# An adaLN transformer block on eight cores: the head rebuilt, from modulation columns to the first query and key

## The diff under test

The columns' products, which had one column of the moving operand, take the same column repeated 96 times (a broadcast operand), and the added filler transposes between them are gone. The warm-up has 48 transposes in place of 32. VectorE and GpSimd make only scale columns now, and VectorE accumulates them in PSUM. Each modulated block stays in its PSUM bank: ScalarE writes it there, copies the high part from it, and VectorE takes all four low parts from it; before, VectorE made the high parts and three low parts, and GpSimd one, from SBUF. GpSimd makes the high part of the first key's weights. The row of the attention gate is multiplied out behind unit 0 and no longer around the first query and key. The transposes go tile by tile as the normalised tiles come. The transfer of `c` is issued by ScalarE, and the first query's weights are loaded ahead of the second block of columns.

```diff
--- before.py
+++ after.py
@@ -34,19 +34,21 @@
 RSQRT_SEED = float(0x5F1FFFF9)
 RSQRT_A, RSQRT_B = 0.703952253, 2.38924456
 HALLEY = 0.375 * RSQRT_A
-WARM_UP = 32
+WARM_UP = 48
+SPREAD = 96
 HI, LO = 0, 1
 SHIFT, SCALE1 = 0, 1
 
 
-DVE_COLS = {2: 0, 3: 1}
-POOL_COL = (1, SCALE1)
+DVE_COLS = (2, 3)
+POOL_COL = 1
 
 ROW_GA, ROW_SB, ROW_CB, ROW_GB = range(4)
 GATE_A, GATE_B = 0, 1
 
 BANK_K, BANK_QV, BANK_E, BANK_SUM = 4, 5, 6, 7
 BANK_WIDE = 4
+BANK_PART = 4
 AHEAD = 4
 
 
@@ -130,7 +132,7 @@
         hid_hl = v_hl
         down = hF
         part, gate_sign = silu[:, 0, :], silu[:, 1, :]
-        cols_part = {k: gate_sign[:, n * 2 * P:(n + 1) * 2 * P] for n, k in enumerate(DVE_COLS)}
+        cols_part = {k: gate_sign[:, n * P:(n + 1) * P] for n, k in enumerate(DVE_COLS)}
         raw = w_int[:, :].rearrange("p (r n) -> p r n", r=RAW)
         staged = as_f32(w_int[:, :])
         cols_in = staged[:, 0:2 * KT * D].rearrange("p (k j a m) -> p k j a m", k=KT, j=KT, a=2)
@@ -157,6 +159,7 @@
         s_xT, s_hF, s_hhi = sem("s_xT"), sem("s_hF"), sem("s_hhi")
         s_hlo_dve, s_hlo_pool = sem("s_hlo_dve"), sem("s_hlo_pool")
         s_wqkhi, s_wqklo, s_wvhi, s_wvlo = sem("s_wqkhi"), sem("s_wqklo"), sem("s_wvhi"), sem("s_wvlo")
+        s_wkhi0 = sem("s_wkhi0")
         s_wogate, s_wohi, s_wolo = sem("s_wogate"), sem("s_wohi"), sem("s_wolo")
         s_q, s_k, s_v = sem("s_q"), sem("s_k"), sem("s_v")
         s_qhi, s_qlo, s_khi, s_klo = sem("s_qhi"), sem("s_qlo"), sem("s_khi"), sem("s_klo")
@@ -177,7 +180,7 @@
 
 
 
-        DVE_LO = [(1, 2, 3), (0, 3), (0, 2, 3)]
+        DVE_LO = [(0, 1, 2, 3), (0, 3), (0, 2, 3)]
         POOL_LO = [[k for k in range(KT) if k not in ks] for ks in DVE_LO]
 
         def item(which, k):
@@ -204,6 +207,10 @@
 
             return prob[:, j, :] if u == LAST else ps[j][:, :]
 
+        def bank_cols(k):
+
+            return 6 + k % 2
+
         def bank_v(h):
 
             return BANK_QV if h else BANK_E
@@ -249,12 +256,11 @@
             def load_row(r):
                 sp.dma_start(row_in[r][:, :, :], wmod_rows[r, :, :, :]).then_inc(d_row[r], 16)
 
-            sp.dma_start(cT[:, :], c).then_inc(d_c, 16)
             for t in range(ST):
                 sp.dma_start(res[:, t, :], x_v[t, :, :]).then_inc(d_x[t], 16)
             for k in range(KT):
                 sp.dma_start(cols_in[:, k, :, :, :], wmod_cols[k, :, :, :, :]).then_inc(d_cols[k], 16)
-                if k == 2:
+                if k == 0:
                     load_w0(0)
             load_w0(1)
             load_w0(2)
@@ -269,8 +275,6 @@
             load_wqk(2)
             load_wv(2)
             load_wqk(3)
-            sp.wait_ge(s_hlo_dve, len(DVE_LO[0]))
-            sp.wait_ge(s_hlo_pool, len(POOL_LO[0]))
             load_row(ROW_SB)
             for u in range(HEADS):
                 if u + 4 < HEADS:
@@ -328,7 +332,7 @@
 
             def split_wqk(h, parts=(0, 1)):
                 for a in parts:
-                    pool.wait_ge(s_wqkhi, 2 * h + a + 1)
+                    pool.wait_ge(s_wqkhi, 2 * h + 1)
                     split_part(h, a).then_inc(s_wqklo, 1)
 
             def split_wv(h):
@@ -358,18 +362,19 @@
                                        ALU.subtract).then_inc(s_hlo_pool, 1)
 
 
-            k, a = POOL_COL
-            pool.wait_ge(d_cols[k], 16)
+            pool.wait_ge(d_cols[POOL_COL], 16)
             pool.wait_ge(s_cs, 1)
-            pool.tensor_tensor(part.rearrange("p (j m) -> p j m", j=KT), cols_in[:, k, :, a, :],
+            pool.tensor_tensor(part.rearrange("p (j m) -> p j m", j=KT), cols_in[:, POOL_COL, :, SCALE1, :],
                                cS[:, :].unsqueeze(2).broadcast_to([P, KT, P]), ALU.mult).then_inc(s_colpool, 1)
             for n, half in enumerate((2 * P, P)):
                 pool.wait_ge(s_colpool, n + 1)
                 pool.tensor_tensor(part[:, 0:half], part[:, 0:half], part[:, half:2 * half], ALU.add).then_inc(s_colpool, 1)
 
             split_wqk(0, [0])
-            split_h(0, slice(0, S))
-            split_wqk(0, [1])
+            pool.wait_ge(d_w0[1], 16)
+            pool.tensor_copy(w_hl[:, 0, HI, D:2 * D], wqkv_raw[:, 0, 1, :, :].rearrange("p k n -> p (k n)")).then_inc(s_wkhi0, 1)
+            pool.wait_ge(s_wkhi0, 1)
+            split_part(0, 1).then_inc(s_wqklo, 1)
             split_wv(0)
             split_wqk(1)
             for u in range(LAST):
@@ -397,6 +402,7 @@
 
         @block.scalar
         def _(act):
+            act.dma_start(cT[:, :], c).then_inc(d_c, 16)
             act.preload_act_table(ACT.Silu)
             act.wait_ge(d_c, 16)
             act.activation(cS[:, :], cT[:, :], ACT.Silu).then_inc(s_cs, 1)
@@ -518,11 +524,12 @@
                            bias=xn_shift[:, :]).then_inc(s_xn_act, 1)
             w0_hi(0)
             for k in range(KT):
-                if k == 2:
-                    w0_hi(1)
                 act.wait_ge(s_xT, k + 1)
                 act.wait_ge(s_mod1, k + 1)
-                modulate(k, slice(0, S), ps[k][:, :], mod1[:, k, SHIFT:SHIFT + 1], mod1[:, k, SCALE1:SCALE1 + 1])
+                act.activation(ps[k][:, :], ps[k][:, :], ACT.Identity, scale=mod1[:, k, SCALE1:SCALE1 + 1],
+                               bias=mod1[:, k, SHIFT:SHIFT + 1]).then_inc(s_hF, 1)
+                act.wait_ge(s_hF, k + 1)
+                act.activation(hT_hl[:, HI, k, :], ps[k][:, :], ACT.Copy).then_inc(s_hhi, 1)
             w0_hi(2)
             wqk_hi(1)
             q_hi(0)
@@ -679,14 +686,13 @@
                 dve.wait_ge(s_e, n + 1)
                 dve.tensor_tensor(res[:, t, :], ps[bank][:, :], res[:, t, :], ALU.add).then_inc(s_acc, 1)
 
-            def row_part(r, first=0, end=KT):
-
-                if first == 0:
-                    dve.wait_ge(d_row[r], 16)
-                    if r:
-                        dve.wait_ge(s_row, r)
-                    dve.tensor_scalar(part, row_in[r][:, 0, :], cS[:, 0:1], None, ALU.mult).then_inc(s_part, 1)
-                for j in range(max(first, 1), end):
+            def row_part(r):
+
+                dve.wait_ge(d_row[r], 16)
+                if r:
+                    dve.wait_ge(s_row, r)
+                dve.tensor_scalar(part, row_in[r][:, 0, :], cS[:, 0:1], None, ALU.mult).then_inc(s_part, 1)
+                for j in range(1, KT):
                     dve.wait_ge(s_part, KT * r + j)
                     dve.scalar_tensor_tensor(part, row_in[r][:, j, :], cS[:, j:j + 1], part, ALU.mult, ALU.add).then_inc(s_part, 1)
 
@@ -718,23 +724,29 @@
                     dve.wait_ge(d_scale, 48)
                     dve.tensor_tensor(gate, gate, sd_row[:, :], ALU.mult).then_inc(s_rowdone, 1)
 
-            def col_part(k, between=()):
-
-                n, a = list(DVE_COLS).index(k), DVE_COLS[k]
+            def col_part(k, between=None):
+
+                n = DVE_COLS.index(k)
                 dve.wait_ge(d_cols[k], 16)
                 dve.wait_ge(s_cs, 1)
-                total = cols_part[k][:, a * P:2 * P]
-                cols = lambda j: cols_in[:, k, j, a:2, :].rearrange("p a m -> p (a m)")
+                total = ps[BANK_PART][:, n * P:(n + 1) * P]
+                cols = lambda j: cols_in[:, k, j, SCALE1, :]
                 dve.tensor_scalar(total, cols(0), cS[:, 0:1], None, ALU.mult).then_inc(s_colpart, 1)
+                if between:
+                    between()
                 for j in range(1, KT):
-                    if j <= len(between):
-                        between[j - 1]()
                     dve.wait_ge(s_colpart, KT * n + j)
-                    dve.scalar_tensor_tensor(total, cols(j), cS[:, j:j + 1], total, ALU.mult, ALU.add).then_inc(s_colpart, 1)
+                    dve.scalar_tensor_tensor(total if j < KT - 1 else cols_part[k], cols(j), cS[:, j:j + 1], total,
+                                             ALU.mult, ALU.add).then_inc(s_colpart, 1)
 
             def mod1_cols(k):
                 dve.wait_ge(s_cols, k + 1)
-                dve.tensor_tensor(mod1[:, k, :], ps[4 + k % 3][:, 0:2], shift_scale0[:, :], ALU.add).then_inc(s_mod1, 1)
+                dve.tensor_tensor(mod1[:, k, :], ps[bank_cols(k)][:, 0:2 * SPREAD:SPREAD], shift_scale0[:, :],
+                                  ALU.add).then_inc(s_mod1, 1)
+
+            def h_lo_first(k):
+                dve.wait_ge(s_hhi, k + 1)
+                dve.tensor_tensor(hT_hl[:, LO, k, :], ps[k][:, :], as_f32(hT_hl[:, HI, k, :]), ALU.subtract).then_inc(s_hlo_dve, 1)
 
             dve.wait_ge(s_const, 4)
             for t in range(ST):
@@ -749,18 +761,13 @@
             mod1_cols(0)
             col_part(2)
             mod1_cols(1)
-            h_hi(0, slice(0, S), 0)
-            col_part(3, [lambda: None, lambda: mod1_cols(2)])
-            h_hi(0, slice(0, S), 1)
+            h_lo_first(0)
+            col_part(3, lambda: mod1_cols(2))
             mod1_cols(3)
-            h_lo(0, slice(0, S), 1)
-            for k in (2, 3):
-                h_hi(0, slice(0, S), k)
```

(68 more changed lines are left out.)

## What the kernel has to compute

```python
mod = (silu(c) @ wmod).reshape(8, 6, 1, 512)
sa, ca, ga, sb, cb, gb = (mod[:, i] for i in range(6))
ga = sign(ga) * maximum(abs(ga), 0.25)           # the same for gb
h = layernorm(x) * (1 + ca) + sa                 # x is 8 x 512 x 512
q, k, v = split(h @ w_qkv)                       # 16 heads of 128
probs = softmax(q k^T / sqrt(128))
values = einsum('bhqk,bhkd->bhkd', probs, v)     # probabilities summed over the queries
x = x + ga * (values @ w_o)
h = layernorm(x) * (1 + cb) + sb
x = x + gb * qlinear(silu(qlinear(h, gate)) * qlinear(h, up), down)   # 8-bit codes times scales
```

## Baseline

| | before |
|---|---|
| median of 3 runs | 328.69 us (328.59 to 328.70) |
| the profiled execution's own time | 330.87 us |
| its span, on the slowest core (core 3) | 329.0 us |
| spans of the eight cores | 320.5 to 329.0 us |
| TensorE busy | 317.4 us (96%) |
| VectorE, ScalarE, GpSimd busy | 212.9, 176.2, 150.6 us |
| bytes moved | 39.90 MB, mean 121 GB/s |

### Profiler output for the unedited kernel

The page is one execution under the profiler, slowest core; times in us unless marked ns, Lnnn a source line. Parts: engine busy times, 40 slices in busy tenths (PEclk is TensorE's granted clock), DMA queues, the critical chain, the costliest instruction groups (busy, mean ns, idle before and its releaser), DMA issues.

```text
span 329.0 us, 4196 instructions; the slowest of 8 cores (320.5 to 329.0 us)
## 1 busy us (share of the span) xinstructions
PE 317.4 (96%) x1454; PEld 267.1 (81%) x1454; DVE 212.9 (65%) x363; ACT 176.2 (54%) x335; POOL 150.6 (46%) x130
## 2 busy tenths in 40 slices
PE   7899999999979999999999999999999998999994
PEld 7898888888858888888888888888877897888883
DVE  2769878776755677388885638475686964633335
ACT  3143584677356856464785765756692432635210
POOL 1335364999278565564767467561920110000003
PEclk9658889999999988999999999999999999999999
DMA  6996442156949516451534520201000008543003
GB/s 173 306 302 199 109 127 67 64 126 166 295 153 312 206 55 176 176 194 32 191 111 146 182 76 0 65 0 34 0 0 3 0 0 231 182 163 99 0 1 132
DMA packets 12551, 39.90 MB, mean 121 GB/s; under 512 B 1776, under 2 KB 1776, under 8 KB 12016
## 3 DMA queue, kind: packets, MB, share of 16 engines
q1 hardware_dynamic: 12528, 39.60, 39.0%
HBM read 38.55 MB, written 1.05 MB: 120 GB/s over the span
## 4 chain that ended last, share of the span: by engine, by line
PE 76%; DMA 8%; POOL 6%; DVE 3%; issue 2%; ACT 2%; SPq 1%; DVEq 0%; POOLq 0%; ACTq 0%
PE bank L885 67%; DMA wo_raw<-wo 4%; POOL w_hl L325 3%; DMA w_int<-wffn 2%; DMA w_int<-wmod_cols 2%; POOL wo_raw L342 2%; PE bank L958 2%; PE bank L1009 2%; PE bank L901 2%; PE bank L1105 1%; DVE prob_sum L657 1%; POOL wo_hl L346 1%; POOL sum_hl L386 1%; SPq L247 1%; PE bank L992 1%
## 5 line engine op out<-in xcount | busy, mean ns | idle before, releaser
L885 PE MATMUL bank<-hT_hl,w_hl 128*128 128x512 f32 (+1 forms) x676 | 157.4, 389 | 1.5 <-ACT w_hl L500 1.5
L885 PEld LDWEIGHTS bank<-hT_hl,w_hl 128*128 128x128 f32 x676 | 126.7, 193 | 27.0 <-ACT w_hl L500 1.8
L325 POOL TENSOR_TENSOR w_hl<-wqkv_raw,w_hl 128x512 fp32r<-128x512 f32 x48 | 62.3, 1312 | 39.6 <-ACT w_hl L416 35.4
L885 PE MATMUL bank<-wo_hl,v_hl 128*128 128x512 f32 x208 | 50.5, 393 | 0.0
L641 DVE TENSOR_REDUCE neg_max<-bank 128x1 f32<-128x512 f32 x64 | 43.7, 691 | 8.6 <-PE bank L885 8.0
L885 PE MATMUL bank<-k_hl,q_hl 128*128 128x512 f32 x192 | 47.0, 394 | 0.0
L445 ACT ACTIVATE bank<-bank,neg_max 128x512 f32<-128x512 f32 x60 | 39.6, 660 | 12.8 <-DVE neg_max L641 12.8
L885 PEld LDWEIGHTS bank<-wo_hl,v_hl 128*128 128x128 f32 x208 | 39.3, 190 | 8.1
L885 PEld LDWEIGHTS bank<-k_hl,q_hl 128*128 128x128 f32 x192 | 36.8, 192 | 7.6
L657 DVE SCALAR_TENSOR_TENSOR prob_sum<-bank,inv_sum,prob_sum 128x512 f32<-128x512 f32 x45 | 33.7, 748 | 1.1
L351 POOL TENSOR_TENSOR v_hl<-v_sum,v_hl 128x512 fp32r<-128x512 f32 x15 | 19.5, 1298 | 27.0 <-ACT v_hl L464 26.9
(11 more groups left out here) (118 smaller groups left out, 387.1 us busy)
## 6 DMA issues: line engine op xcount, KB each, us to landing
w_int<-wffn SPq DMA_DIRECT2D x18, 768.0 KB, 7.0
wqkv_raw<-wqkv SPq DMA_DIRECT2D x15, 512.0 KB, 4.7
wqkv_raw<-wqkv SPq DMA_DIRECT2D x18, 256.0 KB, 3.1
wo_raw<-wo SPq DMA_DIRECT2D x16, 256.0 KB, 5.7
hF<-wmod_rows SPq DMA_DIRECT2D x3, 1024.0 KB, 7.8
w_int<-wmod_cols SPq DMA_DIRECT2D x4, 512.0 KB, 9.7
res<-x SPq DMA_DIRECT2D x4, 256.0 KB, 4.8
w_int<-wmod_rows SPq DMA_DIRECT2D x1, 1024.0 KB, 15.8
```

What stands on the lines that cost most here:

```text
L325: return pool.tensor_tensor(w_hl[:, h % 2, LO, cols], wqkv_raw[:, h % 2, a, :, :].rearrange("p k n -> p (k n)"), as_f32(w_hl[:, h % 2, HI, ...
L885: ins = pe.matmul(out_, lhsT_hl(left), rhs_hl(right), start=start and n == 0, stop=stop and n == len(passes) - 1)
```

## Timing with the edit

The edit saved 1.3% of the run time.

The changed kernel takes 324.4 us (324.18 and 324.54) against 328.65 us (the median of four executions): the ratio is 0.9869, with a 95% interval from 0.9846 to 0.9893, so it is 4.3 us faster. Three more executions, with the cores of one die at a lower clock, took 19 to 37 us longer and are left out, as are such executions of the other kernels.

A forecast was written before the change was run, and what follows sets the result against it. Up to 30 us the kernel was taken as bound by a serial head on TensorE at granted clock 0.50. The head's 6.3 us less and 0.8 us back for the gate's row sum to -5.5 us: 323.2 us, range 320.6 to 327.2.

The forecast's parts named there:

- The clock: In the head on TensorE: column products 96 wide keep the array busier, so the full clock holds through most of it.
- the longer warm-up: Ahead of the first columns: 48 transposes at 195 ns end near 11.1 us and end the gap between warm-up and columns.
- ScalarE's 1.38 us per block: After the transposes, near 15.8 us, ScalarE paces: modulation 0.78 us and copy 0.60 us, four times, about 5.5 us.
- The head's size: Up to the first query's end: 23.5 us with waits for columns against 29.85 us, 6.3 us less.
- The late row: In unit 1: the attention gate's row behind unit 0 holds ScalarE ahead of the maxima; 0.8 us taken back.
- The rival: In the head: narrow products still lose the clock, wider products and 24 first projections run at 0.50; about 331 us.

## Looking back

### Why the prediction was right, and where its reason was short

**The outcome.** 323.2 us with a range from 320.6 to 327.2 was forecast, 324.4 us came: faster, and inside the range. The sum was -5.5 us, the measured difference is -4.3 us.

**The main cause.** Two limits lay on top of each other in the head, and the change takes away both: TensorE at a granted clock of 0.50 behind one-column products, and VectorE's split of the modulated input from SBUF to SBUF, whose passes stand still while GpSimd splits weights. Either part by itself is worth little: the kernel before with 96-wide columns alone gains 1.0 us (ratio 0.9969); the changed kernel keeps only 1.0 us of its gain with one-column products put back (0.9968, with an interval that reaches 1.0007), and only 1.0 us with the split through SBUF put back (0.9970). Both together, in the kernel before and with nothing else, give 3.6 us (0.9891, from 2.1 to 5.0 us by the interval), of the 4.3 us of the whole change (0.9869). No run kept the split in SBUF with GpSimd at rest, so the shares of the standing still and of the casts that went to ScalarE are not known.

**The clock was forecast rightly.** The prediction said that wider column products would hold the full clock. In the changed kernel they do: from 10 to 28 us all eight cores show 1.00, where the kernel before had 0.53 to 0.81; with the columns one wide again all eight fell to 0.50. The Trainium skill ("TensorE: Matmul & The Clock Gate", section "What's actually happening") says that "the default state is throttled, and activity releases the throttle"; the width of 1 against 96 in the same program agrees with it. The width is not enough by itself: in the kernel before with 96-wide columns the clock still fell to 0.50 on six cores of eight, for 3 to 7 us. Which other part of the change keeps it up is not fully shown; with 32 warm-up transposes in place of 48 it fell on three cores, with the split put back through SBUF on two.

**The clock's reason was half wrong.** The prediction also counted on the longer warm-up to close the gap ahead of the columns, by 48 times 195 ns, to 11.1 us. The 48 transposes ended at 9.14 us, and a wait of 1.57 us stayed (1.83 us before). With 32 transposes in the changed kernel the clock fell on three cores of eight for about 3 us, the first query came 0.7 us later on the mean of the cores, and the time was 324.04 us, not measurably different (0.9880 against 0.9869). So the longer warm-up goes with a steadier clock, in one profile each, but with no gain in the kernel's time that could be measured. The term was mis-sized because 195 ns is a mean over a slow start: 12 transposes ran from 4 to 6 us, 21 from 6 to 8 us.

**What was missing.** The prediction gave the clock as the only reason for the shorter head and priced the new path by ScalarE's 1.38 us per block, without asking what the old path would have cost at full clock. The cause is in the profile before: a cast of 0.42 us that took 1.51 us, and a subtraction of 0.69 us that took 1.66 us, both beside GpSimd's 4.45 us of weight splits. At the lower clock TensorE hid it: the slowest core had no wait of TensorE on VectorE there, while two cores whose clock was back by 20 us waited 0.7 us for such a subtraction. The rule of the shared ports (the Trainium skill, "SBUF — State Buffer", section "Who interferes with whom") tells which passes are at risk: casts among others, and those that take two inputs from SBUF; the same subtraction with one input from PSUM took 0.68 us beside GpSimd.

**ScalarE did not pace.** The prediction put ScalarE's four blocks on the path behind the transposes. In the changed kernel the chain of waits shows ScalarE on none of the eight cores up to the first query; on the slowest it goes over the transfer of a block of columns, GpSimd's column (13.12 to 15.50 us) and TensorE's products.

**The head's size was right for the profiled cores, in part by luck.** The first query was forecast for 23.5 us and ended at 23.26 us, 6.6 us earlier on the slowest cores of the two profiles. Two errors cancel in it: ScalarE was to begin its blocks at 15.8 us and began at 14.16, and the end of the last copy was to lie 1.2 us ahead of the first query's and lay 2.65 us ahead. The figure it was taken from, 29.85 us, was that of a late core in a long execution: the profiled execution of the kernel before took 330.87 us, 2.2 us above its median, and its slowest core had the lowest clock of all, 0.955. On the mean of the eight cores the first query moved from 28.7 to 22.8 us, 5.9 us, and GpSimd's first product for the gate from 59.9 to 54.9 us, 5.0 us. Part of the 6.6 us by which the two spans differ (329.0 and 322.4 us) belongs to that execution and not to the change.

**The late row was sized about right.** The prediction took 0.8 us back because the attention gate's row, multiplied out behind unit 0 (the first head), would hold up unit 1. With the row put back to where it was before, a wait of TensorE of 1.70 us in unit 1 is gone, 1.3 us are lost in the head, and the ratio is 0.9848 against 0.9869, which would be 0.7 us; the intervals overlap, so the size rests on the trace (2.0 us won from the first scores to those of unit 2, less the 1.3).

**The rival did not come.** The strongest rival in the prediction was that the clock is lost even with the wider products, for about 331 us. No core of the changed kernel showed a clock below 1.00 in the head.

### What to carry to other kernels

When an engine looks busy without a break at half its clock, price the path behind it at full clock before you count the gain: here the wider columns alone were worth 1.0 us and with the next limit gone 3.6 us. Look in the trace for one instruction form with two durations on VectorE, and for GpSimd at work beside the longer one; moving one input to PSUM, or the cast to ScalarE, took the wait away here. Compare a profiled execution's own time with the median before taking a term's size from it.

### What the runs showed of the hardware that was not expected

- The granted clock reads 1.00 from the start, but in the changed kernel the warm-up's transposes ran at 11 to 12 in 2 us until 6 us and at 21 in the 2 us after it; the first reading of that row is not yet the pace of the array.
- In the profile of the kernel before, all eight cores had a granted clock of 0.81 for 6 to 15 us between 34 and 52 us; in the other profiles at most a single core was below 1.00 there. No run here shows what set it off. The Trainium skill ("TensorE: Matmul & The Clock Gate", section "Seeing it yourself") names a peak-current limit that takes a die to 13/16 of the clock; 13/16 is 0.8125, which agrees. It also says that the limit holds while the load lasts, and that doesn't agree: the clock came back to 1.00 while TensorE worked on, and the other seven profiles, with nearly the same work, don't show it there.
- Of the cores 0 and 1, 2 and 3, 4 and 5, 6 and 7 one ended 4 to 6 us after the other in the profile after (322.1 and 316.1, 321.3 and 317.2, 322.4 and 317.4, 320.7 and 315.0 us). The time is set by the late ones. The chains of all four of these hold a transfer of `wo` of 12.6 to 14.2 us and one of the feed-forward weights of 6.5 to 7.0 us. The slowest core's:

```profile
72.58 14.15 DMA wo_raw<-wo
264.43 6.99 DMA w_int<-wffn
```

Of the early ones none holds the second; cores 3 and 4 hold a transfer of `wo` of 13.0 us, cores 1 and 7 neither. The Trainium skill ("HBM Reference", section "Specifications (TRN2)") says that the two cores of a domain share the bandwidth of its memory. That would fit, but it is not shown: no run here varied the partner, and in the profile before cores 2 and 3 both ended late (327.1 and 329.0 us).
